# Start of a macaron block on 8 cores: input and weight loads reordered, first normalisation moved forward, dummy transposes added

### Which function is being tuned?

```python
x = x + 0.5 * ffn0(layernorm(x))     # stage A: token shift, W_r, W_k, W_v; squared relu, sigmoid gate
x = x + attn0(layernorm(x))          # stage B: w_qkv, w_proj, bias b_proj
x = x + 0.5 * ffn0(layernorm(x))     # stage C
x = x + 0.5 * tern(layernorm(x))     # stage D: ternary weight, bias
x = x + attn1(layernorm(x))          # n0 to n31, m0 to m15: W_qkv, W_out; 16 heads of 64, softmax
x = x + 0.5 * tern(layernorm(x))     # stage E and the last updates
# in ffn0:
x_prev = concatenate([zeros, x[:, :-1]])
r = sigmoid((mu_r * x + (1 - mu_r) * x_prev) @ W_r.T)
k = (mu_k * x + (1 - mu_k) * x_prev) @ W_k.T
out = r * (square(relu(k)) @ W_v.T)
```

### Which lines change?

SyncE's queue carries batches 1 to 3 of the input straight behind batch 0; W_r and W_v move behind W_k in ScalarE's queue. W_qkv of attention 1 goes ahead of the three biases. VectorE normalises A0 ahead of its part of the mixing weights. The dummy transposes at the start become 20, and 4 more stand between the transpose of A0 and its keys; those wait for the `mu` copies on VectorE.

```diff
-WARM_UP, KEEP_WARM = 16, 8
+WARM_UP, KEEP_WARM = 20, 8
...
     pe="""
-    A0.turn A0.keys A0.gates setup.attn0_w A1.turn ...
+    A0.turn warm.4 A0.keys A0.gates setup.attn0_w A1.turn ...
     dve="""
-    A0.stats A0.moments setup.first_w A0.normalise A1.stats ...
+    A0.stats A0.moments A0.normalise setup.first_w A1.stats ...
...
         def setup_sync(sp):
             sp.dma_start(x_flat[:, 0, :], xin_v[:, 0, :]).then_inc(u["x_loaded0"], 16)
-            for k, w in ((FR, W_r), (FV, W_v)):
-                sp.dma_start(w_raw[:, k, :], w).then_inc(u["ffn_w_loaded"], 16)
             sp.dma_start(x_flat[:, 1:NB, :], xin_v[:, 1:NB, :]).then_inc(u["x_loaded"], 16)
...
+            sp.dma_start(w1_raw[:, 0:3 * HD], W_qkv1[:, :]).then_inc(u["attn1_w_loaded"], 16)
             for row, b in ((bproj_b, b_proj0), (btern_b, bias_tern), (bout_b, b_out1)):
                 sp.dma_start(row[:, :], b.rearrange("(o c) -> o c", o=1).to_broadcast([P, C])
                              ).then_inc(u["bias_loaded"], 16)
-            sp.dma_start(w1_raw[:, 0:3 * HD], W_qkv1[:, :]).then_inc(u["attn1_w_loaded"], 16)
...
         def setup_act_loads(act):
-            act.dma_start(w_raw[:, FK, :], W_k).then_inc(u["ffn_w_loaded"], 16)
+            for k, w in ((FK, W_k), (FR, W_r), (FV, W_v)):
+                act.dma_start(w_raw[:, k, :], w).then_inc(u["ffn_w_loaded"], 16)

         def keep_warm(pe, count):
             pe.wait_ge(u["mu_ready"], 3)
             for _ in range(count):
                 pe.transpose(banks[MU_BANK][:, 0:P], ident[:, :], ident[:, :])
```

More of the change, by code:

```diff
@@ L48 @@
     pe="""
-    A0.turn A0.keys A0.gates setup.attn0_w A1.turn A0.values A1.keys A1.gates setup.tern_sum A2.turn A1.values
+    A0.turn warm.4 A0.keys A0.gates setup.attn0_w A1.turn A0.values A1.keys A1.gates setup.tern_sum A2.turn A1.values
     A3.turn A2.keys A3.keys A2.gates B0.turn A2.values A3.gates A3.values B0.queries B0.values B1.turn B0.scores
@@ L116 @@
     dve="""
-    A0.stats A0.moments setup.first_w A0.normalise A1.stats A1.moments A2.stats A2.moments A3.stats A3.moments
+    A0.stats A0.moments A0.normalise setup.first_w A1.stats A1.moments A2.stats A2.moments A3.stats A3.moments
     A1.normalise A2.normalise A0.branch setup.tern_abs A0.update B0.stats B0.moments A3.normalise A1.branch
```

### What did one profiled run look like?

How to read it: one execution, slowest core, us unless ns; L and a number is a source line. 1 busy time by engine, 2 the same in 40 slices (tenths; PEclk the granted TensorE clock), 3 DMA queues, 4 the chain that set the end, 5 groups by cost and what they waited for, 6 DMA issues and landing times.

```text
span 222.4 us, 7019 instructions; the slowest of 8 cores (219.6 to 222.5 us)
## 1 busy us (share of the span) xinstructions
PE 208.6 (94%) x1808; PEld 168.4 (76%) x1808; DVE 157.6 (71%) x432; ACT 123.5 (56%) x300; POOL 108.3 (49%) x173
## 2 busy tenths in 40 slices
PE   6699989998999999999999999999999999999882
PEld 5499868797987777868877778797887877876661
DVE  3728988889696889687776766687657576673643
ACT  4246587624688666745746455675564575744500
POOL 6226265347638647673635435454822573533302
PEclk9999999999999999999999999999999999999999
DMA  3899200000999899489294865945994689524001
GB/s 81 139 149 218 48 1 0 4 0 23 221 221 223 195 214 220 113 192 230 58 218 94 211 144 133 247 98 144 220 197 108 156 203 215 144 57 111 28 11 38
DMA packets 18722, 29.63 MB, mean 133 GB/s; under 512 B 2666, under 2 KB 14460, under 8 KB 18556
## 3 DMA queue, kind: packets, MB, share of 16 engines
q1 hardware_dynamic: 18536, 29.12, 57.7%
q10 hardware_dynamic: 148, 0.07, 0.1%
HBM read 3.49 MB, written 0.52 MB: 18 GB/s over the span
## 4 chain that ended last, share of the span: by engine, by line
PE 73%; DVE 12%; issue 8%; DMA 2%; POOL 1%; ACT 1%; DVEq 1%; SPq 0%; ACTq 0%; POOLq 0%
PE bank L972 12%; PE bank L957 8%; PE bank L933 7%; PE bank L1010 7%; PE bank L958 6%; PE bank L913 4%; PE bank L988 3%; PE bank L914 3%; PE bank L915 3%; PE bank L942 3%; PE bank L1027 2%; DMA w_raw<-in_L_ffn_W_v 2%; PE bank L546 2%; PE bank L581 2%; PE bank L1028 2%
## 5 line engine op out<-in xcount | busy, mean ns | idle before, releaser
L1204 POOL TENSOR_TENSOR key_sums<-w_raw 128x256 f32<-128x256 f32 x62 | 44.8, 732 | 43.5 <-ACT w_raw L1090 42.5
L1134 DVE TENSOR_REDUCE nm<-bank 128x2 fp32r<-128x512 f32 x64 | 43.1, 689 | 17.6 <-PE bank L933 16.2
L1090 ACT ACTIVATE w_raw<-bank 128x512 f32<-128x512 f32 x64 | 36.9, 597 | 21.1 <-PE bank L958 20.4
L1098 ACT CAST qk_parts<-bank 1x256 fp32r<-1x256 f32 x64 | 23.2, 363 | 26.7 <-PE bank L942 25.6
L1198 POOL TENSOR_TENSOR halves_of<-k_sum,halves_of 128x256 fp32r<-128x256 f32 x32 | 23.4, 738 | 26.1 <-ACT halves_of L1105 25.7
L957 PE MATMUL bank<-qk_parts 128*128 128x256 f32 x128 | 34.9, 300 | 0.5 <-ACT qk_parts L1098 0.3
L972 PE MATMUL bank<-w_raw,v 128*32 128x256 f32 x512 | 33.7, 383 | 0.0
L958 PE MATMUL bank<-qk_parts 128*128 128x256 f32 x128 | 32.5, 281 | 0.0
L957 PEld LDWEIGHTS bank<-qk_parts 128*128 128x128 f32 x128 | 24.1, 188 | 6.9 <-issue 6.6
L933 PE MATMUL bank<-qk_parts 128*128 128x256 f32 x128 | 27.3, 298 | 0.2 <-ACT w_raw L1090 0.2
L958 PEld LDWEIGHTS bank<-qk_parts 128*128 128x128 f32 x128 | 24.2, 189 | 0.0
(11 more groups left out here) (144 smaller groups left out, 417.2 us busy)
## 6 DMA issues: line engine op xcount, KB each, us to landing
qk_parts<-halves_of SPq DMA_DIRECT2D x64, 256.0 KB, 4.2
qk_parts<-halves_of SPq DMA_DIRECT2D x64, 128.0 KB, 3.6
w_raw<-in_L_attn_W_qkv SPq DMA_DIRECT2D x1, 1536.0 KB, 16.3
wout<-in_L_attn_W_out SPq DMA_DIRECT2D x8, 64.0 KB
out<-x SPq DMA_DIRECT2D x4, 128.0 KB, 1.7
x<-in_x SPq DMA_DIRECT2D x1, 384.0 KB, 5.8
w_raw<-in_L_attn_w_qkv SPq DMA_DIRECT2D x1, 192.0 KB, 5.8
x<-in_x SPq DMA_DIRECT2D x1, 128.0 KB, 2.3
```

The source lines that it names most:

```text
L1090: eng.activation(p1[:, t.exp_at, par, :, :], halves(S_BANK[par], S), ACT.Exp, scale=ATTN1_SCALE).then_inc(q["exp_ready"], 1)
L1134: eng.tensor_reduce(nm1[:, t.slot, :, M_ROW[par]], halves(MAX_BANK[par], S), AX_X, ALU.max, negate=True).then_inc(q["max_ready"], 1)
L1204: eng.tensor_tensor(key_sums[:, t.n // 2 % 2, 2 * (t.n % 2) + par, :], p1[:, t.exp_at, par, 0, :], p1[:, t.exp_at, par, 1, :], ALU.add).th ...
```

### How fast was the old version?

| | |
|---|---|
| time, median of 3 runs | 224.76 us (224.21 to 225.48) |
| the profiled execution's own time | 225.03 us |
| its span, slowest core | 222.5 us |
| TensorE matmul busy over the span | 94% |
| TensorE busy from 42 to 50 us | 7.91 of 8.00 us |
| VectorE busy from 24 to 26, 26 to 28 us | 1.99, 1.84 of 2.00 us |
| load of input batches 1 to 3 (384 KB), issued at 2.46 us | 6.2 us to landing |
| load of W_qkv of attention 1 (1536 KB), issued at 6.36 us | 12.2 us to landing |
| the three bias loads, issued from 4.94 to 5.89 us | 5.1, 5.1, 6.6 us to landing |
| clearing of qk_parts on GpSimd after the ternary bias | 1.06 and 0.94 us |
| variance of B1 on GpSimd | starts at 21.85 us |
| granted clock, every stretch up to 50 us, core 0 | 1.00 |
| spans of the 8 cores | 222.5, 221.1, 221.3, 222.4, 219.8, 222.1, 219.6, 221.4 us |

### Faster or slower?

Slower: a run takes 1.4% more time than it did.

The changed kernel took 228.02 us (median of 6 runs, 227.25 to 229.2) against 225.07 us of the kernel before (6 runs, 224.21 to 225.54): a ratio of 1.014, 95% interval 1.0101 to 1.0178. It is 3 us slower. The profiled execution took 227.47 us. Ratios in this document leave out the runs in which one die ran at a clearly lower granted clock; the medians 225.26 (before, experiments 1 to 4) and 226.85 (experiment 4) still count two and one of them.

A forecast was written before the change was run, and what follows sets the result against it. TensorE, nearly always busy from 45 us, was taken as the bound, so start gains reach the end. Of 3.3 us at the start GpSimd's biases left less: 224.76 - 1.2 - 0.5 = 223.1 us, range 221.3 to 224.5.

The forecast's parts named there:

- W_v, issued later but with less ahead of it, should land near 6.3 us as now: At the start: W_v, moved to ScalarE's queue, was to land near 6.3 us, no later than before.
- Full pace by A0's keys: First 15 us: every core at full pace by batch 0's first key products, which start about 0.4 us earlier.
- these terms: At the start: 2.9 us from full pace plus 0.4 us from earlier keys, 3.3 us together.
- The reason that I gave for the half pace: Core 0's slow start: slow matmuls come behind TensorE pauses, 0.60 us before the mu transpose, 0.62 before the keys.
- The biases behind the 1.5 MB load: GpSimd before B1: biases land near 18.6 us, B1's transpose comes near 23.2 instead of 24.36, gaining 1.2 us.
- the sum I then took off, 1.7 us: Whole kernel: 1.2 us at B1's transpose and 0.5 us more, taken from 224.76 us.
- the last 0.5 us (VectorE catching up): VectorE: a few tenths caught up by having its other inputs earlier, entered in the sum as 0.5 us.
- The way to end slower: At B1: biases land after 21 us, GpSimd holds B1 some 2 us longer, about 226 us; slower had chance 0.06.
- That what the start gains reaches the end: From 45 us on TensorE is nearly always busy, so an early gain reaches the end unless another engine takes it.

The follow-up runs named there:

- experiments 1 to 4: Changed kernel with W_r, W_v in SyncE's queue ahead of (226.42 us) or behind batches 1 to 3 (226.79), SyncE's other loads held (230.14), W_qkv behind biases (226.85).
- experiment 4: Changed kernel with the 1.5 MB W_qkv load behind the three biases again, W_r and W_v still in ScalarE's queue: 226.85 us, ratio 1.009.

### Why was the prediction wrong?

I forecast 223.1 us, faster; it became 228.02 us, slower by 1.4%. The main cause is the move of two feed-forward weights, W_r and W_v, to ScalarE's queue, where they share the DMA engines with the 384 KB of input and the loads behind it in SyncE's queue. That move alone, in the kernel before, gave 227.63 us against 225.10 (ratio 1.0114, 1.0061 to 1.0166).

- **The step that failed: "W_v, issued later but with less ahead of it, should land near 6.3 us as now".** W_v is the last of the weights for which all of TensorE's work waits. It landed at 11.3 us on the slowest core, and the first product behind it started at 9.0 to 11.4 us over the cores, against 5.9 to 6.4 before. I counted what lay ahead in its own queue and left out what ran beside it. With SyncE's other loads held back until the weights had landed, the same load from the same queue took 3.0 us on the mean of the eight cores (2.68 to 3.43) instead of 6.7 (6.10 to 8.45). Between 5 and 8 us on the slowest core ScalarE's queue moved 0.15 of 0.70 MB, between 8 and 11 us 0.03 of 0.81 MB. With the weights behind the input but in one queue with it, the wait ended 2.3 us earlier on the mean core; putting the input ahead of them accounts for the other 1.2 us of the 3.5.

  The Trainium skill ("DMA: Bandwidth & Descriptors", Queues, rings and completion order) says that each DMA engine takes turns between the queues that have work, a whole packet at a time. The trace agrees in part: from 8 to 11 us 68 packets of ScalarE's queue, of 0.5 KB or less, ran on the slowest core beside 187 of SyncE's, 60 of them W_qkv's of 12 KB and 0.63 us each, and got 4% of the bytes; but the counts are not one to one, and from 5 to 8 us they were 328 against 772.

  The large packets explain the smaller part. With W_qkv put behind the biases again, and the weights still in ScalarE's queue, W_v took 5.98 us on the mean core instead of 6.72. With only the two weights moved in the kernel before it took 5.65 us, and there all packets of both queues on the slowest core from 5 to 10 us were under 2 KB. So the plain question that I did not put is what the other queue will be moving at that time; how large its packets are comes second. The Trainium skill ("DMA: Bandwidth & Descriptors", Issuing engines are not separate DMA queues) says that loads issued from different engines end on the same 16 DMA engines and interleave, and that a second issuing engine saves only issue time. The 3.0 against 6.7 us agree with the interleaving.

- **Full pace by A0's keys (the first key products of batch 0), with eight more dummies: right in itself, lost in the change.** The pause before the mu transpose grew from 0.60 to 4.80 us, four more dummies (0.8 us) could not fill it, and the granted clock fell to 0.50; all eight cores began the keys at 1.10 to 1.19 us. With both moves of loads undone and the dummies kept, all eight cores ran at full pace and the kernel took 223.92 us against 225.10 (ratio 0.9938). Its worth was overrated: I put 3.3 us on these terms, measured were 1.2 us, dummies and earlier normalisation together. Batches 1 to 3 became the next wait (1.56 us on the slowest core), and a new wait of 0.5 to 0.9 us for a copy of queries and keys came up at 61 to 63 us on every core. The reason that I gave for the half pace, pauses of TensorE, is not what separates the cores of the kernel before: core 5 shows no idle time ahead of the mu transpose and ran the keys in 1.19 us, core 4 had 0.41 us and ran them in 0.67. Whether the dummies helped by closing the pauses or by being more work stays open.

- **The biases behind the 1.5 MB load: the mechanism was right, the size was not, and it did not act in the change.** I let them land near 18.6 us and cost only a part of the gain. Of the sum I then took off, 1.7 us, the last 0.5 us (VectorE catching up) rests on no row and was singled out by no run, and my own words, most of 1.2 us and a few tenths, give less. With the weights put back alone, the third bias landed at 19.4 us on the slowest core, GpSimd waited 3.70 us, TensorE 2.64 us at B1, and the kernel took 226.42 us against 225.26 (ratio 1.0059, 1.0025 to 1.0094): with early weights this move costs 1.2% (0.9938 against 1.0059), more than the dummies and the earlier normalisation bring. In the changed kernel the third bias landed near 17.6 us, and GpSimd reached it at 22.03 us without a wait, since all before it was later still.

- **The way to end slower was the wrong one.** I named biases that land after 21 us and about 226 us. In the change they were not waited for; the loss came from the weights. The two costs overlap: against the kernel with neither move of loads (ratio 0.9938), the weights' move alone adds 1.5% (ratio 1.009), the biases' move alone 1.2% (1.0059), both together 2.0% (1.014).

- **That what the start gains reaches the end: held for a loss, only partly for a gain.** In the changed kernel B1's transpose (the first TensorE work of stage B for batch 1) was 2.7 us late on the mean of the eight cores, and the span was 2.7 us longer; on the slowest core it was 3.3 and 3.2 us. With both moves of loads undone B1's transpose was 1.7 us early on the mean core, but the span only 0.6 us shorter. The new wait at 61 to 63 us took 0.5 to 0.9 us of the rest; on the slowest core 0.4 us was not placed.

### What carries over to other kernels?

A small load that everything waits for gained nothing here from another queue, since other loads ran beside it on the same DMA engines: keep it ahead of them in one queue. Holding the others back also brings it in early (3.0 against 6.7 us), but whatever waits for them pays: here the kernel took 230.14 us. Before a load is moved, list which loads lie behind it and who waits for each; one late load can hide another, so that undoing one move shows the other and not the full gain. Dummy products can fill a pause of known length, but they only help when the wait behind them does not grow.

### What did the runs show of the hardware?

- Two queues share the DMA engines, and the small load pays: a 64 KB load took 3.0 us on the mean core with the other queue's loads held back, 5.65 us beside loads whose packets were all under 2 KB on the core looked at, and 6.7 us with some packets of 12 KB among them.
- Beside packets of 12 KB in SyncE's queue, ScalarE's queue of 0.5 KB packets fell from 0.15 MB in 3 us to 0.03 MB in 3 us, with the DMA engines 89% and then 98% busy (changed kernel, slowest core).
- SyncE's own issue can slow: the second bias load took 0.43 us to issue before, ahead of W_qkv, and 1.50 us in the changed kernel, as the second load behind it. In the kernel before the loads behind W_qkv slow too (two in 1.57 us from 7.31 us). The cause was not tested.
- The granted clock of the records and the pace can disagree at the start. In the kernel before, the keys took 1.19 us on core 0 where 1.00 is recorded, as against 0.67 on core 6. After a pause in the trace they agree: 0.50 recorded, and 1.19 us.
- The granted clock falls in a pause and stays down behind it: around 4.18 us of idle TensorE, up to 26.89 us, it fell to 0.50 and stayed there to 32 us, in the run with SyncE's loads held back.
